# Transposes moved from TensorE to the DMA queue, variances from sums, and a new order of every engine

**Profiler page.** The page is one execution under the profiler, slowest core; times in us unless marked ns, Lnnn a source line. Parts: engine busy times, 40 slices in busy tenths (PEclk is TensorE's granted clock), DMA queues, the critical chain, the costliest instruction groups (busy, mean ns, idle before and its releaser), DMA issues.

```text
span 1456.9 us, 29046 instructions
## 1 busy us (share of the span) xinstructions
PE 1393.6 (96%) x8115; PEld 772.4 (53%) x8237; DVE 1310.7 (90%) x3033; ACT 936.2 (64%) x1438; POOL 721.0 (49%) x1646
## 2 busy tenths in 40 slices
PE   3999999999999999999999999999999999999975
PEld 1455555555555555555555555555555555555532
DVE  5778999999999999999999999999999999998885
ACT  4556766666666666676666667666666766666553
POOL 3224455554545555454555545555554555555433
PEclk9999999999999999999999999999999999999997
DMA  9100011111011111101111110111111010000011
GB/s 315 40 1 0 23 52 59 52 59 52 29 51 51 58 51 58 51 29 51 51 58 51 58 51 27 53 51 58 51 58 50 25 56 22 29 22 30 22 38 50
DMA packets 39053, 72.65 MB, mean 50 GB/s; under 512 B 2716, under 2 KB 5160, under 8 KB 38952
## 3 DMA queue, kind: packets, MB, share of 16 engines
q1 hardware_dynamic: 35328, 67.12, 12.8%
q10 hardware_dynamic: 3624, 4.53, 1.0%
HBM read 38.08 MB, written 33.55 MB: 49 GB/s over the span
## 4 chain that ended last, share of the span: by engine, by line
PE 86%; DVE 6%; issue 4%; POOL 1%; ACT 1%; DMA 1%; ACTq 0%; DVEq 0%; POOLq 0%
PE bankZ L918 22%; PE bankH L918 21%; PE bankG L918 21%; PE bankF L934 6%; PE bankA L876 3%; PE bankY L946 3%; PE bankT L876 3%; PE bankK L989 2%; PE bankK L990 2%; PE bankT L1017 2%; DVE tT_lo L714 1%; DVE h_scaled L779 1%; DVE absmax L735 1%; POOL rsqrt L342 1%; DVE ffn_out L698 1%
## 5 line engine op out<-in xcount | busy, mean ns | idle before, releaser
L340 POOL TENSOR_TENSOR var_eps<-mean_var,eps 128x4 f32<-128x4 f32 (+2 forms) x146 | 71.1, 487 | 507.4 <-DVE mean_var L730 507.2
L466 ACT ACTIVATE z<-bankZ,z_bias,z_scale 128x512 f32<-128x512 f32 x128 | 99.6, 778 | 294.4 <-PE bankZ L918 294.3
L918 PE MATMUL bankZ<-xT_hi,wz_hi 128*128 128x512 f16 x512 | 195.7, 382 | 5.1 <-DVE xT_lo L786 5.1
L918 PE MATMUL bankZ<-xT_lo,wz_hi 128*128 128x512 f16 x512 | 195.6, 382 | 0.0
L918 PE MATMUL bankZ<-xT_hi,wz_lo 128*128 128x512 f16 x512 | 195.3, 381 | 0.0
L918 PE MATMUL bankG<-h_hi,wg_hi 128*128 128x512 f16 x512 | 194.0, 379 | 1.0 <-DVE y L709 0.9
L918 PE MATMUL bankH<-xT_hi,wh_hi 128*128 128x512 f16 x512 | 194.0, 379 | 0.0
L918 PE MATMUL bankH<-xT_lo,wh_hi 128*128 128x512 f16 x512 | 194.0, 379 | 0.0
L918 PE MATMUL bankH<-xT_hi,wh_lo 128*128 128x512 f16 x512 | 194.0, 379 | 0.0
L918 PE MATMUL bankG<-h_lo,wg_hi 128*128 128x512 f16 x512 | 194.0, 379 | 0.0
L918 PE MATMUL bankG<-h_hi,wg_lo 128*128 128x512 f16 x512 | 194.0, 379 | 0.0
(11 more groups left out here) (156 smaller groups left out, 3302.0 us busy)
## 6 DMA issues: line engine op xcount, KB each, us to landing
x_ring<-in_x SPq DMA_DIRECT2D x32, 1024.0 KB, 5.4
out_dram<-x_ring SPq DMA_DIRECT2D x128, 256.0 KB, 2.0
raw_g<-in_W_g ACTq DMA_DIRECT2D x1, 1024.0 KB, 10.7
y<-in_weight ACTq DMA_DIRECT2D x1, 1024.0 KB, 5.3
y<-in_W_zf ACTq DMA_DIRECT2D x1, 512.0 KB, 6.9
y<-in_W_zs ACTq DMA_DIRECT2D x1, 512.0 KB, 7.9
y<-in_W_hf ACTq DMA_DIRECT2D x1, 512.0 KB, 8.8
y<-in_W_hs ACTq DMA_DIRECT2D x1, 512.0 KB, 9.8
```

Of the source, the lines that this page charges most:

```text
L466: nc.scalar.activation(z_sb[:, :], pZ[:, :], ACT.Sigmoid, bias=z_bias[:, 0, b:b + 1], scale=z_scale[:, 0, b:b + 1]).then_inc(z_ready, 1)
L918: last = nc.tensor.matmul(ps[:, :], *operands[n], start=n == 0, stop=n == 3 * NB - 1)
```

**Old kernel.**

| | before |
|---|---|
| median time (3 runs) | 1458.13 us (1457.86 to 1462.22) |
| the profiled execution | 1458.68 us |
| span of its trace | 1456.9 us |
| mean granted TensorE clock | 0.992 of full speed |
| TensorE busy | 1393.6 us, 96% |
| VectorE busy | 1310.7 us, 90% |
| ScalarE busy | 936.2 us, 64% |
| GpSimd busy | 721.0 us, 49% |
| DMA queue of SyncE (q1) | 67.12 MB, 12.8% of 16 engines |

**Computes.**

```python
def mixer(x, W_zf, b_zf, W_hf, b_hf, W_zs, b_zs, W_hs, b_hs, W_g, b_g):
    z_fast = sigmoid(x @ W_zf + b_zf)                 # 256 columns; the same for slow
    h_fast = scan(1.0 - z_fast, z_fast * (x @ W_hf + b_hf))   # along the sequence
    h = concat([h_fast, h_slow])
    return sigmoid(h @ W_g + b_g) * h

def ffn(x, weight):
    xh = x @ H                                        # Hadamard, 512 x 512
    scale = clip(max(abs(xh), axis=-1), 1e-5) / 7
    xq = clip(round(xh / scale), -8, 7) * scale       # 4-bit levels
    return xq @ ternary(weight).T

x = x + layernorm(mixer(layernorm(x), ...))
x = x + layernorm(ffn(layernorm(x), weight))
```

**Change tried.** x: ScalarE writes the normalized tile into PSUM, ScalarE and VectorE split it into two float16 halves (`x_split`), and one DMA transpose of 128x1024 float16 brings both halves into `xT`. t: after the butterflies, ScalarE and VectorE split `butterfly2` into `t_split`, and a second DMA transpose brings it into `tT`; the last ten items take TensorE for it still. Variances of t and of the FFN output: the VectorE operation that makes the tile also sums it (`accum_out`), GpSimd multiplies the sum by 1/512, and ScalarE squares the difference from the mean and sums it. The FFN output stays in its PSUM bank. SyncE's program is unrolled and issues stores, loads and both transposes in one queue. The order of every engine's slot and nearly all lags are new. The core of the diff:

```diff
-BNX, XN, TX = 5, 4, 4
-HL, G, Y, TY, T = -1, -4, -5, -9, -9
-TN, TT, HD, QV = -10, -11, -11, -11
-FF, FS, FN, SUM = -12, -12, -12, -13
-T_END, TN_END, QV_END = -10, -11, -12
-F_END, FN_END, SUM_END = -13, -14, -15
+LX, LY, LT, LF = 5, -9, -10, -14
+XS, XN, XH, XL, XD = 6, 5, 5, 4, 5
+SC, SH, SL = -1, 0, -1
+G, GT, GL, Y, YT, YS, T, TM, TV = -4, -5, -4, -5, -8, -8, -9, -9, -9
+TN, TB, TW, TH, TL, TD = -10, -11, -10, -10, -11, -9
+HD, QM, QV, QT = -12, -12, -12, -12
+FF, FM, FA, FV, FN, SUM, OUT = -13, -13, -14, -13, -14, -14, -14
...
 @block.sync
+            def refill(step, c):
+                all_stored(step, c)
+                sp.wait_ge(x_in[c], (step + held) * 16)
+                load(step + held, c)
+            def x_transposed(k, kj):
+                c, i = kj // NB, kj % NB
+                sp.wait_ge(xs_ready, k + 1)
+                if after(k, 1):
+                    sp.wait_ge(xT_in, k * 16)
+                if after(k, BODY):
+                    sp.wait_ge(h_ps, chunk_end(k, kj) - BODY)
+                dst = xT[:, c, :, :, i * P:(i + 1) * P].rearrange("p h b t -> p (h b) t")
+                src = xs[:, kj % 2, :, :].rearrange("p h d -> p (h d)")
+                sp.dma_start_transpose(dst, src).then_inc(xT_in, 16)
+            def t_transposed(k):
+                sp.wait_ge(ts_ready, k + 1)
+                if k >= 1:
+                    sp.wait_ge(tT_in, k * 16)
+                if k >= 2:
+                    sp.wait_ge(had_ps, k - 1)
+                dst = tT[:, k % 2, :, :].rearrange("p h (b t) -> p (h b) t", b=NB)
+                sp.dma_start_transpose(dst, ts[:, :, :].rearrange("p h d -> p (h d)")).then_inc(tT_in, 16)
+            def slot(s):
+                k = s + OUT
+                if active(k):
+                    store(k)
+                    step, c = (k - 1) // BODY, (k - 1) % BODY // NB
+                    if k % NB == 0 and k > 0 and step + held < N // BODY:
+                        refill(step, c)
+                if active(s + XD):
+                    x_transposed(s + XD, (s + XD) % BODY)
+                if active(s + TD) and not wide(s + TD):
+                    t_transposed(s + TD)
...
 @block.gpsimd
+            def ffn_mean(k, b):
+                gp.wait_ge(f_ready, k + 1)
+                gp.tensor_tensor(mv[:, b % 2, 3, 0:1], y_sum[:, 1, :], per_row[:, :], ALU.mult).then_inc(mean_f, 1)
+            def t_mean(k, b):
+                gp.wait_ge(t_ready, k + 1)
+                gp.tensor_tensor(mv[:, b % 2, 2, 0:1], y_sum[:, 0, :], per_row[:, :], ALU.mult).then_inc(mean_t, 1)
+ slot: ffn_eps, butterfly_1, ffn_mean, butterfly_2, rstds, t_mean
...
 @block.scalar
-                nc.scalar.activation(xn[:, kj % 2, :], x_tile(k), ACT.Identity,
+                nc.scalar.activation((pK if early(k) else pA)[:, :], x_tile(k), ACT.Identity,
                                      bias=nb[:, bj, 0:1], scale=rs[:, bj, 0:1]).then_inc(xn_ready, 1)
+            def t_spread(k, bj):
+                act.wait_ge(t_ready, k + 1)
+                act.wait_ge(mean_t, k + 1)
+                nc.scalar.activation(junk[:, 0, :], x_tile(k + RING), ACT.Square, bias=mv[:, bj % 2, 2, 0:1], scale=-1.0,
+                                     accum_out=mv[:, bj % 2, 2, 1:2]).then_inc(var_t, 1)
+            def ffn_spread(k, bj):
+                act.wait_ge(mean_f, k + 1)
+                nc.scalar.activation(junk[:, 1, :], pF[:, :], ACT.Square, bias=mv[:, bj % 2, 3, 0:1], scale=-1.0,
+                                     accum_out=mv[:, bj % 2, 3, 1:2]).then_inc(var_f, 1)
+ slot: norm_ffn, z_sigmoid, norm_t, levels, t_spread, one_minus_z, ffn_spread,
+       norm_x, levels_transposed, t_hi, gate_sigmoid, x_hi, state_hi
...
 @block.vector
-                v.tensor_tensor(fb[:, :], pF[:, :], w_row[:, :], ALU.mult).then_inc(f_ready, 1)
+                v.scalar_tensor_tensor(pF[:, :], pF[:, :], 1.0, w_row[:, :], ALU.mult, ALU.mult,
+                                       accum_out=y_sum[:, 1, :]).then_inc(f_ready, 1)
                 v.scalar_tensor_tensor(x_tile(k), pY[:, :], rs[:, bj, 1:2], x_tile(k),
-                                       ALU.mult, ALU.add).then_inc(t_ready, 1)
+                                       ALU.mult, ALU.add, accum_out=y_sum[:, 0, :]).then_inc(t_ready, 1)
-            def t_stats(k, b):
-            def ffn_stats(k):
+                    v.tensor_tensor(ts[:, 1, :], u2[:, :], ts[:, 0, :], ALU.subtract).then_inc(ts_ready, 1)
+                v.tensor_tensor(xs[:, kj % 2, 1, :], (pK if early(k) else pA)[:, :], xs[:, kj % 2, 0, :],
+                                ALU.subtract).then_inc(xs_ready, 1)
+ slot: batch, scan, levels_max, t_lo, t_sum, x_lo, gated, levels_scale, state_lo,
+       last_sum, levels_inverse, x_stats, ffn, z_times_h, y_stats
...
 @block.tensor
-                    ffn(s, j)
-                    y_transposed(s, j)
-                    t_transposed(s, j)
-                    z_product(s, j, slice(0, 10))
-                    hadamard_product(s, j)
-                    z_product(s, j, slice(10, 3 * NB))
-                    h_product(s, j)
-                    x_transposed(s, j)
-                    if active(s + QV):
-                        levels_transposed(s + QV)
-                    gate_product(s, j)
+                hadamard_product(s, j)
+                gate_product(s + GT, (j + GT) % BODY, slice(8, 12))
+                z_product(s, j)
+                h_product(s, j, slice(0, 8))
+                ffn(s, j)
+                h_product(s, j, slice(8, 12))
+                t_transposed(s, j)
+                y_transposed(s, j)
+                gate_product(s + G, (j + G) % BODY, slice(0, 4))
+                levels_transposed(s)
+                gate_product(s + G, (j + G) % BODY, slice(4, 8))
```

More of the change, by code:

```diff
@@ L76, in ending @@
         return isinstance(s, int) and s >= N
-    def left(k, lag):
-        return N + lag <= k < N
     def in_batch(s):
-        return not isinstance(s, int) or s < N - F_END
+        return not isinstance(s, int) or s < N - LF
     def batched(s):
[L88 to L92, removed]
+        items = [s + LX, s + LY, s + LT, s + LF]
+        return [k if active(k) else None for k in items]
     def columns(s):
@@ L101, in early @@
         return isinstance(k, int) and k in (1, 3)
-    def late(k):
-        return isinstance(k, int) and k >= N + QV
     def wide(k):
-        return isinstance(k, int) and k >= N + TN
+        return isinstance(k, int) and k >= WIDE
     def after(k, d):
@@ L279, in store, with load @@
[L279 to L288, removed]
+            def load(step, c):
+                sp.dma_start(ring[:, step % held, c, :, :], x_p[c, step, :, :, :]).then_inc(x_in[c], 16)
@@ L289, in store, with all_stored @@
+            def store(k):
+                step, c, i = k // BODY, k % BODY // NB, k % NB
+                sp.wait_ge(out_ready, k + 1)
+                sp.dma_start(out_p[c, step, i, :, :], ring[:, step % held, c, i, :]).then_inc(stored[i], 16)
+            def all_stored(step, c):
                 for i in range(NB):
                     sp.wait_ge(stored[i], step * (16 * B) + 16 * (c + 1))
[L292 to L296, removed]
+            def refill(step, c):
+                all_stored(step, c)
+                sp.wait_ge(x_in[c], (step + held) * 16)
+                load(step + held, c)
@@ L297, in _, with first_loads @@
+            def first_loads(s):
+                if s == FIRST:
+                    load(0, 0)
+                    sp.wait_ge(got_h, 32)
+                    load(0, 1)
+                if s in range(-3, 7, 2) or s == 9:
+                    step, c = (1 + (s + 3) // 4, (s + 3) % 4 // 2) if s < 7 else (held - 1, B - 1)
                     if (step, c) == (1, 0):
                         sp.wait_ge(got_g, 16)
-                    if step:
-                        sp.wait_ge(x_in[c], 16 * step)
@@ L301, in _ @@
[L301 to L310, removed]
+                    if (step, c) == (held - 1, B - 1):
+                        sp.wait_ge(tern_ps, NB)
@@ L313, in _ @@
+                    sp.wait_ge(x_in[c], 16 * step)
+                    load(step, c)
+            for s in range(FIRST, LAST + 1):
+                first_loads(s)
+                slot(s)
+            for c in range(B):
+                all_stored(N // BODY - 1, c)
         @block.gpsimd
@@ L320, in _, with ffn_eps @@
             chain = 5
+            def ffn_mean(k, b):
[4 more added lines that the diff above has]
+                gp.tensor_tensor(mv[:, b % 2, 2, 0:1], y_sum[:, 0, :], per_row[:, :], ALU.mult).then_inc(mean_t, 1)
+            def ffn_eps(s, j):
+                done = (s - STATS0) * chain
+                f_item, qk = batched(s)[3], (j + LF) % BODY
+                if f_item is not None:
+                    gp.wait_ge(qi_ready, f_item + 1)
+                if after(s - STATS0, 1):
+                    gp.wait_ge(pool, done)
```

(192 more changed lines are left out.)

281 lines of the change are left out of this document (94 added, 187 removed).

**Estimate beforehand.** It took TensorE to bound the steady part (198.94 of 200 us busy). From 1458 it took 103 us for transposes leaving TensorE, added 15 for short waits and 5 for late transposes and fill: 1375 us, range 1348 to 1425.

**Outcome.** The kernel now needs 6.3% less time.

| | before | after |
|---|---|---|
| median time | 1457.99 us (4 runs) | 1366.15 us (4 runs, 1363.35 to 1372.45) |
| ratio to before | | 0.937, 95% interval 0.936 to 0.939 |
| span of the trace | 1456.9 us | 1362.6 us |
| TensorE busy | 1393.6 us | 1286.2 us |
| VectorE busy | 1310.7 us | 1145.0 us |

The change made the kernel 92 us faster. First the timeline of TensorE in one steady slot of the kernel after; it answers to the earlier trace rows.

A forecast was written before the change was run, and what follows sets the result against it.

The forecast's parts named there:

- The saving on TensorE: Steady slots: two groups of four transposes leave TensorE, slot 10.61 to 9.74 us, about 103 us over some 118 slots.
- the allowances for waits: Added to the reduced time: 15 us for short TensorE waits in steady slots, 5 us for late transposes and the fill.
- The forecast of 103 us for 118 slots: Slots still using the short Hadamard block: each shrinks by 0.87 us without two transpose groups, to a floor near 1355.
- The step on VectorE: VectorE per slot: loses two 0.69 us statistics passes and two of four aggregations, 9.94 to 8.4, or 8.7 with sum reads.
- The allowance for short waits: Steady slots: three nearly full engines with fixed orders cost TensorE short waits, 0.12 us a slot, 15 us in all.
- this collision: SyncE's queue: loads can delay the transpose that ends a chunk; 5 us together with the transfer latency added at the start.
- the fill: Start of the kernel: gains a transfer's latency from the DMA transposes; 5 us together with transposes delayed by loads.
- ScalarE was put at 9.1 us a slot: ScalarE per slot: 7.09 plus two squaring passes like the 0.81 us normalization, about 8.7, or 9.1 with their sums.
- The way to the other side: DMA queue: 256 KB transposes over 5.5 us, one after the other, pace slots at 11 us or more; near 1510; slower 0.15.
- the 4 us (twice a store) of the forecast: SyncE's queue: a transpose takes twice a 2.0 us store, so two fill 8 us of each 9.74 us slot.

**Why the prediction was right, and where its steps were not.**

The time was forecast at 1375 us (1348 to 1425) and came out at 1366.15. The saving on TensorE carries the forecast and was right; that the allowances for waits added up so well was partly luck, as their causes were others.

- **The main cause of the gain is TensorE's time**, as the prediction said: it was busy for 198.94 of 200 us, and two groups of four float32 transposes, 0.43 us each, left it. The slot went from 10.61 to 9.74 us, exactly those 0.87. With 0.87 us of useless repetition given back to TensorE in the 96 slots of the loop, and everything else as changed, the slot was 10.61 again and the kernel took 1441.6 us. The forecast of 103 us for 118 slots is about met: the trace has 98.6 us less between the first and the last z product (TensorE's product that opens a slot), and would have about 107 less without the long slots of either kernel.
- **The step on VectorE was right in size, but its reason was not needed.** It let VectorE follow the shorter slot by losing two statistics passes, and its busy time after (8.7 us a slot forecast, 8.62 measured) was met. It is true that VectorE would have been the next bound: with three of each four TensorE transposes of x and t left out of the kernel before and nothing else changed, the slot stopped at 10.2 us with no idle time named in VectorE's list, and the kernel took 1423.8 us. But the new order of steps was by itself enough to lift that bound. With the time of all the old statistics work put back into VectorE, in the new order, and the input load moved by two slots, the slot stayed at 9.74 us and the kernel took 1354.5 us, against 1357.4 without that work. (The variances in use still came from ScalarE there, so what a wait for VectorE's own statistics would cost stays open.) Whether the loss of the statistics would have been enough in the old order too, no run shows. In the changed kernel itself, with its load where it was, two statistics passes put back cost 8 us (1374.5), most of it in the slots that begin a chunk. With absmax, q_scale and q_inverse, three dependent steps, put next to each other again on top of the old work, most slots were 10.39 us and the time 1409.1: VectorE lost 0.24 us a slot to the three steps, and 0.54 to a collision of its last sum with GpSimd's butterflies (1.22 us in place of 0.68). The prediction costed operations by their busy time and didn't count what the places of the operations are worth.
- **The allowance for short waits, 0.12 us a slot or 15 us, had the right size and the wrong cause, which was luck.** It was meant for three engines with fixed orders that run nearly full. From 240 to 1160 us of the trace TensorE waits for nothing but transposes of x; the mean slot is 0.09 us over 9.74, and all of that is in the slots that begin a chunk. There a 1,024 KB load goes into SyncE's queue 0.5 us ahead of the transpose that completes the chunk, which then lands after 6.2 to 8.1 us in place of 3.1. With the load moved by two slots every slot was 9.74 and the kernel took 1357.4 us. The prediction named this collision but put it, with the fill, at 5 us.
- **ScalarE** was put at 9.1 us a slot and measured 8.47. A squaring pass was taken as 0.81 us; it is listed with 0.70, and the next operation starts 0.6 us behind it. The read of its sum is listed with 0.19 us, but the next operation starts 0.10 us behind it. Two of each are 1.4 us, and 7.09 + 1.4 = 8.5.
- **Start and end**, put at 5 us together with the late transposes: the first z product starts 1.6 us later and the stretch after the last one's start is 2.8 us longer, 4.4 in all.
- **The way to the other side**, transposes above 5.5 us that pace the slot, did not come: a transpose that follows no load lands after 3.1 us, less than the 4 us (twice a store) of the forecast, and two of them end to end are 6.1 of the slot's 9.74 us. Behind a load it did take over 5.5 us, but in one slot of four.

**What to carry to other kernels.**

When one engine is full in every steady slot, price what leaves it by the distance of starts, not by the listed durations, and then look up at what length the next engine's list is free of gaps: that, and not its busy share, is how far the gain reaches. That length depends on the order of the list too, so dependent small steps belong apart, each behind a long neighbour (0.72 against 0.96 us for the three steps here). After a move, look whether an operation of VectorE with two inputs in SBUF now meets GpSimd's work: here that cost more than the dependent steps did. When a transfer becomes part of the critical data path, look at what goes into the same queue just ahead of it, and move bulk loads to a step whose transposes are not awaited.

**What the runs showed of the hardware.**

- VectorE and GpSimd took turns where a VectorE sum of two SBUF tiles met GpSimd's butterflies, which read SBUF: 0.68 us became 1.22 for the sum, 0.73 became 1.18 for the butterfly that started behind it. In the changed kernel none of the 128 sums took over 0.69 us. The page "SBUF — State Buffer" of the Trainium skill (section "Who interferes with whom") calls this an exclusive lock on a shared pair of ports, taken by whichever operation starts first, for its whole length; the ends at 705.83, 706.38 and 706.97 us agree with it. A tiny GpSimd operation on 128x4 elements is hit as well: in the changed kernel the one that meets VectorE's split of t (702.68 to 703.36) is listed from 702.69 to 703.41, 0.72 us, and the like one just ahead of it with 0.20.
- A DMA transpose of 128x1024 float16 from SBUF to SBUF landed 3.1 us after its issue, against 2.5 for a plain store of the same size in this kernel, and took SyncE 1.23 to 1.30 us to issue against 0.57. Right behind a 1,024 KB load in the same queue it landed after 6.2 to 8.1 us and took up to 1.72 us to issue.
- Reads of accumulated sums cost VectorE next to nothing: listed with 0.08 and 0.14 us, but in the kernel with two statistics passes back the next operation is listed as starting with them, at 703.41 and at 708.17 us.
